# A vision-transformer layer with routed experts on one core: middle groups written out, first rounds reordered, weight load in quarters, shift products spread, routing one slot later

## The chip, the cores and the metric

The kernel runs on one core of one Trainium2 chip. The metric is device time in microseconds (us): 1822.97 us for the kernel before, the median of three runs (1819.29 to 1828.12).

## What is computed

64 images of 3 x 224 x 224 are cut into 196 patches of 768 numbers, and each patch becomes a token of 192 numbers. Then comes attention with 12 heads of 16 (rotary positions on half of each head), a residual, and a feed-forward part in which each token goes to one of 4 experts:

```python
h = patchify(x) @ W.T + b                                  # 64 x 196 x 192
h = h + attention(layernorm(h))                            # 12 heads, softmax over 196 keys
z = layernorm(h)
top = argmax(z @ Wg + bg)                                  # one of 4 experts for a token
h = h + gelu(z @ W1[top] + b1[top]) @ W2[top] + b2[top]    # 192 -> 768 -> 192
```

## The kernel before, in words

**Two phases.** Phase 1 (lines 310 to 1334) does everything up to the routing and stores each token's row in HBM, with lists of the tokens of each expert. Phase 2 (from line 1336) gathers 128 tokens of one expert at a time, 101 tiles, and does the expert's two products. Engines run programs of their own and meet by semaphores.

**Groups, images, slots.** Phase 1 takes 16 groups of GI = 4 images; a group is 7 tiles of 112 tokens. An image has 12 slots, one for each head. In a slot TensorE (PE) makes `scores` of a head five slots ahead (line 681, into one of two `s_bank`), then `scores_T` of its own head (line 701), then the slot's jobs. VectorE (DVE) takes the maximum of each `scores` bank (`row_max`, line 1037); PE may make head H of `scores` when the maxima of the heads up to H - 2 are done. ScalarE (ACT) takes the exponential of `scores_T` (line 899), and after every four heads PE multiplies by V (`pv`, line 714). Jobs run beside this and share three PSUM banks, `work`, in turn: making the next group's tiles (patch product, norm, QK product, rotary, split in three bf16 parts), finishing the image before (divide, output product, residual), the gate's logits (`D`), and the routing of the group before. The tables of slots at lines 82 to 92 set the order in each engine, and every engine walks the same lists.

**Routing.** On DVE the steps `hot` and `seen` come in slots 10 and 11 of a group's second image (i = 1). In the third image (i = 2) PE's `route` product (line 673) stands in slot 0, ahead of that slot's patch product, and DVE's `place` (line 1015) in slot 1. From slot 3 on GpSimd (POOL) writes the lists, one indirect DMA a tile.

**Bodies.** `all_bodies` (line 244) runs `prologue`, `first` (group 0), a loop of 7 turns with two `mid` groups in each (groups 1 to 14), `last` (group 15) and `tail`. Inside the loop the waits compare with values held in registers. SyncE (SP) has a loop of 6 turns of its own (line 552), and the last two groups written out.

**Prologue.** Round n of NT + 3 = 10 makes tile n's patch product, the norm of tile n - 1, QK of n - 2, and transposes and splits n - 3. Within a round DVE's order is: bias and statistics of tile n (`badd`, `bn`, `aggr`), `norm` of n - 1, then `first_less_hi` (line 1055) and `first_low` (line 1062) of n - 3. After round 3 DVE runs `prepare_rest` (line 1151): constants that are needed only later. From round 7 (`FIRST_SCORES`) four heads of image 0 are made in each round.

**Stacking.** The split parts of an image go through HBM to their places in `qst` and `kst`: `stack` (line 479) on SP issues 6 DMAs, waits until they have landed and issues 12 more. PE's first `scores` of an image waits for them (line 686). In group 0 SP also loads the experts' first weights and fills the lists (`prepare_phase2`, line 458). The row maxima are put into two rows of `qst` by two DMAs from ACT's queue (`shift`, line 854), for which `scores_T` of the next image waits (line 704).

**Second weights and shift products.** `load_w2` (line 529) issues all of the second weights, 2304 KB, ahead of `last`, and so ahead of `stack` of the group's fourth image. In the fourth image of `last`, slots 0 to 7, PE's `shift_w1` (line 789) makes eight products of 384 columns in `s_bank`, and DVE's `add_shift` (line 1172) adds each to the first weights in two instructions.

Of the kernel before, what the change touches and what calls it, by code (L numbers as in the profile page):

```python
# [44 lines left out]
NE, HID = 4, 768  # L45
# [6 lines left out]
GI = 4  # L52
# [37 lines left out]
ROUTE = ((1, "hot", 10), (1, "seen", 11), (2, "route", 0), (2, "place", 1))  # L90
# [48 lines left out]
def body_jobs(kind):  # L139

    if kind == "prologue":
        return [prologue_jobs(), [(0, "negmax", 0), (1, "trM", 0), (1, "shift", 0)]]
    if kind == "tail":
        return [jobs_of(0, False, (True, True, False), False), jobs_of(1, False, (False, True, True), False),
                jobs_of(2, False, (False, False, True), False),
                jobs_of(3, False, (False, False, True), False)]
    out = []
    for i in range(GI):
        first, last = kind == "first", kind == "last"
        done = (not (first and i == 0), not (first and i <= 1), not first)  # L150
        out.append(jobs_of(i, not last, done, not (last and i == 3)))
    return out


FIRST_SCORES = NT
WORK_JOBS = ("patchA", "trH", "qk", "trQ", "V", "trO", "trN", "wo", "trM", "route")
# [87 lines left out]
def all_bodies(eng, run):  # L244

    run(Body("prologue", 0, 0))
    run(Body("first", 0, 0))
    with eng.Fori(0, (NG - 2) // 2) as pair:
        run(Body("mid", pair * 2 + 1, 1, pair, pair))
        run(Body("mid", pair * 2 + 2, 0, pair + 1, pair))  # L250
    run(Body("last", NG - 1, 1))
    run(Body("tail", NG, 0))


def build(nc, xT, wtok, wqk, wv, wo, w1, b1, w2, btok, bqk, bv, bo, wg, bg, b2, rope_cos, rope_sin,
# [6 lines left out]
    with ExitStack() as whole:  # L262
# [31 lines left out]
        shift_written = sem("shift_written")  # L294
        shift_added = sem("shift_added")
# [14 lines left out]
        with ExitStack() as ctx:  # L310
# [120 lines left out]
            def _(sp):  # L431
# [67 lines left out]
                def run(bd):  # L499
# [29 lines left out]
                def load_w2():  # L529
# [3 lines left out]
                    sp.dma_start(w2_sb, w2).then_inc(loaded2, 16)  # L533
# [18 lines left out]
                with sp.Fori(0, (NG - 2) // 2 - 1) as pair:  # L552
# [4 lines left out]
                load_w2()  # L557
# [4 lines left out]
                sp.wait_ge(loaded2, 16)  # L562

            @block.tensor
            def _(pe):
# [160 lines left out]
                def do_jobs(bd, i, slot, image):  # L726
                    for job, arg in bd.jobs(i, slot):
# [20 lines left out]
                        elif job == "route":  # L748
                            route(bd, i, bd.finished(i, "route")[0])

                def run(bd):
                    groups_at[0] = bd.g
                    if bd.kind == "prologue":
                        for n in range(NT + 3):
# [17 lines left out]
                    for i in range(GI):  # L772
                        image = bd.g * GI + i
                        for slot in range(NH):
# [5 lines left out]
                            if bd.kind == "last" and i == GI - 1 and slot < 2 * NE:  # L780
                                shift_w1(slot)
# [7 lines left out]
                def shift_w1(n):  # L789
# [15 lines left out]
            def _(act):  # L805
# [66 lines left out]
                def run(bd):  # L872
                    if bd.kind == "prologue":
                        for n in range(NT + 3):
# [32 lines left out]
            def _(dve):  # L907
# [160 lines left out]
                def do_jobs(bd, i, slot, image, late=None):  # L1068

                    for job, arg in bd.jobs(i, slot):  # L1070
# [10 lines left out]
                        elif job == "trQ" and bd.kind == "prologue":  # L1081
# [13 lines left out]
                        elif job == "place":  # L1095
                            places_of(bd, i)
                        elif job == "negmax":
                            split_max(image + 1)

                def run(bd):  # L1100
                    if bd.kind == "prologue":
                        for n in range(NT + 3):
# [3 lines left out]
                            if n == 3:  # L1106
                                prepare_rest()
# [12 lines left out]
                    for i in range(GI):  # L1120
                        image = bd.g * GI + i
                        for slot in range(NH):
# [7 lines left out]
                            if bd.kind == "last" and i == GI - 1 and slot < 2 * NE:  # L1130
                                add_shift(slot)
# [19 lines left out]
                def prepare_rest():  # L1151

                    dve.tensor_copy(identb[:, :], ident[:, :]).then_inc(consts_set, 1)
# [4 lines left out]
                          wg_step, 3)  # L1158
                    chain(dve.tensor_tensor(shift_pick[:, :], ident[0:4 * NE, 0:NE], ident[0:4 * NE, NE:2 * NE],
# [7 lines left out]
                    dve.wait_ge(wqk_ordered, 2)  # L1167
                    dve.memset(onT[KC:KC + 1, :, :], 1.0).then_inc(consts_set, 1)
# [3 lines left out]
                def add_shift(n):  # L1172
# [3 lines left out]
                    dve.wait_ge(shift_written, n + 1)  # L1176
                    half, some = slice(f * HID // 2, (f + 1) * HID // 2), slice(64 * f, 64 * f + 64)
                    dve.tensor_tensor(w1a_sb[:, e, half], w1a_sb[:, e, half], s_bank[f][:, 0:HID // 2], ALU.add)
                    dve.tensor_tensor(w1b_sb[some, e, :], w1b_sb[some, e, :], s_bank[f][some, 0:HID // 2],
                                      ALU.add).then_inc(shift_added, 1)  # L1180
# [481 lines left out]
```

## Time and profile before

| | |
|---|---|
| median of 3 runs | 1822.97 us (1819.29 to 1828.12) |
| profiled execution | 1826.15 us, its span 1824.3 us |
| mean granted TensorE clock | 0.964 |
| busy: PE, PE weight loads, DVE, ACT, POOL | 1676.2, 1389.1, 1166.8, 826.1, 978.1 us |
| prologue, group 0 | to 87.1, 87.1 to 163.8 us |
| groups 1 to 14 (the loop) | 163.8 to 1246.2 us |
| group 15, tail and change of phase, phase 2 | 1246.2 to 1318.5, to 1356.5, to 1824.3 us |

Times in the trace count from the span's start. A group is taken from ACT's exponential of its first head to that of the next group's (for group 15 to its last head). A granted clock of 1.0 is 2.4 GHz, 0.5 is 1.2 GHz; a value between is a mean over a stretch at both levels. "issue" as what ended a wait means that nothing the profile shows ended it.

### The profile page before, as it was taken

How to read it: one execution, taken by the hardware profiler on the slowest of the kernel's cores; microseconds unless marked ns; L12 is line 12 of the kernel's file. 1: busy time of each engine (PE TensorE's matmuls, PEld its weight loads, DVE VectorE, ACT ScalarE, POOL GpSimd, SP SyncE). 2: the span in 40 equal slices, each digit the busy share in tenths (PEclk: the TensorE clock that was granted, in tenths of full speed). 3: DMA queues.
4: the chain of work that ended last, by engine and by line, in shares of the span. 5: the costliest groups of instructions: out<-in, count | busy, mean ns of one | idle time of the engine just before them, and what ended most of it. 6: DMA issues, size and time to landing. Idle time of an engine off the chain costs nothing. (4 is left out here: it accounts for less than half of the span.)

```text
span 1824.3 us, 50690 instructions
## 1 busy us (share of the span) xinstructions
PE 1676.2 (92%) x14254; PEld 1389.1 (76%) x14255; DVE 1166.8 (64%) x3765; ACT 826.1 (45%) x1916; POOL 978.1 (54%) x1537
## 2 busy tenths in 40 slices
PE   5699998999999999999999989998939999999999
PEld 4577777777777777778777777776529999999998
DVE  3466876878677677867868767776544444444443
ACT  1365655555455555555556555554312222222222
POOL 4254656556464555646556565562235555555554
PEclk9899999999999999999999999998659999999999
DMA  4454534435344444444434444434011111111111
GB/s 132 107 144 105 142 103 114 124 91 136 94 106 110 102 129 102 125 101 113 127 92 128 102 114 115 94 85 128 1 34 40 44 46 41 43 40 45 42 43 39
DMA packets 170136, 165.23 MB, mean 91 GB/s; under 512 B 122230, under 2 KB 139090, under 8 KB 169802
## 3 DMA queue, kind: packets, MB, share of 16 engines
q1 hardware_dynamic: 153514, 142.33, 31.0%
q0 software_dynamic: 13344, 19.74, 3.8%
q8 instruction: 105, 1.72, 0.4%
q10 hardware_dynamic: 3072, 0.61, 0.2%
q14 instruction: 101, 0.83, 0.2%
HBM read 113.43 MB, written 48.82 MB: 89 GB/s over the span
## 5 line engine op out<-in xcount | busy, mean ns | idle before, releaser
L1043 DVE TENSOR_REDUCE nmax<-s_bank 98x2 f32<-98x392 f32 x768 | 425.5, 562 | 233.6 <-PE s_bank L691 218.2
L899 ACT ACTIVATE prob<-st_bank 98x392 f32<-98x392 f32 x768 | 380.7, 496 | 412.9 <-PE st_bank L709 378.4
L691 PE MATMUL s_bank<-kst,qst 96*98 96x196 bf16 x1536 | 270.0, 259 | 44.1 <-DVE nmax L1043 24.6
L691 PEld LDWEIGHTS s_bank<-kst,qst 96*98 96x98 bf16 x1536 | 164.1, 126 | 144.7 <-DVE nmax L1043 73.1
L709 PE MATMUL st_bank<-qst,kst 98*98 98x196 bf16 x1536 | 257.6, 255 | 7.4 <-DMA qst<-nT 5.7
L1534 ACT ACTIVATE hT<-h_bank 128x768 f32<-128x768 f32 x101 | 81.8, 810 | 338.7 <-PE h_bank L1492 335.5
L1500 PE MATMUL y_bank<-x_sb,hT 128*128 x1212 | 214.1, 327 | 0.9 <-DVE y L1573 0.9
L1262 POOL TENSOR_TENSOR qkT<-qkT,part 96x448 f32<-96x448 f32 x105 | 108.3, 1032 | 194.3 <-ACT part L807 194.3
L1551 DVE TENSOR_SCALAR xn<-got 128x192 f32<-128x192 f32 x202 | 73.2, 403 | 192.8 <-DMA got<-token_rows,row_idx 192.6
L1500 PEld LDWEIGHTS y_bank<-x_sb,hT 128*128 128x128 f32 x1212 | 194.6, 191 | 1.6 <-issue 1.5
L709 PEld LDWEIGHTS st_bank<-qst,kst 98*98 98x98 bf16 x1536 | 157.7, 127 | 37.8 <-issue 24.1
L977 DVE CUSTOM_DVE_ANT_0 junk<-h,wg_sb 112x192 bf16<-112x192 f32 x448 | 181.7, 442 | 0.2
L721 PE MATMUL o_bank<-prob,v_sb 98*17 98x196 f32 x3072 | 174.7, 342 | 0.6 <-ACT prob L899 0.6
L612 PE MATMUL work<-wqk_sb,hnT 96*112 96x384 f32 x448 | 168.9, 500 | 5.6 <-ACT hnT L807 5.6
L1431 POOL DMA_INDIRECT got<-token_rows,row_idx x101 | 115.4, 1142 | 96.4 <-DVE hb L1556 74.9
L1447 POOL DMA_INDIRECT out_dram<-y,out_idx x101 | 105.5, 1044 | 110.1 <-POOL out_idx L1442 82.2
L1487 PE MATMUL h_bank<-xnT,w1a_now 128*128 128x128 f32 x1212 | 153.2, 277 | 1.2 <-ACT xnT L1526 1.2
L1487 PEld LDWEIGHTS h_bank<-xnT,w1a_now 128*128 128x128 f32 x1212 | 149.5, 193 | 2.1 <-ACT xnT L1526 2.0
L581 PE MATMUL work<-wtok_sb,x_sb 128*112 128x192 f32 x672 | 136.6, 341 | 8.8 <-DMA btok_sb<-btok_dram 8.8
L1284 POOL DMA_INDIRECT expert_lists<-tok_now,place_i x112 | 110.9, 991 | 40.9 <-issue 32.7
L587 PE MATMUL work<-wtok_sb,x_sb 128*112 128x192 f32 x672 | 129.2, 329 | 0.0
L1269 POOL TENSOR_TENSOR part<-qkT,part 96x448 bf16<-96x448 f32 x105 | 108.7, 1035 | 28.6 <-ACT part L807 28.2
(133 smaller groups left out, 2923.1 us busy)
## 6 DMA issues: line engine op xcount, KB each, us to landing
x_sb<-xT_dram SPq DMA_DIRECT2D x112, 336.0 KB, 3.4
parts<-part SPq DMA_DIRECT2D x384, 73.5 KB, 2.8
qst<-parts SPq DMA_DIRECT2D x384, 73.5 KB, 2.3
kst<-parts SPq DMA_DIRECT2D x384, 73.5 KB, 2.3
token_rows<-h SPq DMA_DIRECT2D x16, 594.1 KB, 4.7
x_sb<-w_dram SPq DMA_DIRECT2D x1, 2304.0 KB, 10.8
qst<-nT ACTq DMA_DIRECT2D x128, 4.6 KB
expert_lists<-tok_now,place_i POOLq DMA_INDIRECT x112
```

The costliest lines, as they stand in the source:

```text
L581: pe.matmul(bank[0:TP, 0:E], x_sb[:, t, j, :], wtok_sb[:, j, :], start=(j == 0), stop=False)
L587: mm = pe.matmul(bank[0:TP, 0:E], x_sb[:, t, j, :], wtok_sb[:, j, :], start=(j == 0), stop=(j == PJ - 1))
L612: mm = pe.matmul(bank[0:TP, 0:2 * E], hnT[0:KC + c, c, t * TP:(t + 1) * TP], wqk_sb[0:KC + c, c, :], start=(c == 0), stop=(c == 1))
L691: mm = pe.matmul(s_bank[hd % S_BANKS][0:QC, k * TOK:(k + 1) * TOK], qst[0:SK, f, s, k * QC:(k + 1) * QC], kst[0:SK, f, s, :], start=True, ...
L709: mm = pe.matmul(st_bank[hd % 2][0:QC, k * TOK:(k + 1) * TOK], kst[:, i, s, k * QC:(k + 1) * QC], qst[:, i, s, :], start=True, stop=True)
L721: mm = pe.matmul(o_bank[32 * q:32 * q + HD + 1, 0:TOK], v_sb[:, par, 2 * i + k, hd, :], prob[:, prob_of(i, hd), k, :], start=(k == 0), sto ...
L899: act.activation(prob[:, prob_of(i, slot), :, :], st_bank[slot % 2][0:QC, 0:2 * TOK].rearrange("p (k t) -> p k t", k=2), ACT.Exp, scale=fl ...
L977: ins = dve.tensor_tensor_reduce(junk[:, e, :], h2[:, par, t, 0:E], wg_sb[:, e, :], 1.0, 0.0, ALU.mult, ALU.add, logit[:, e, t:t + 1])
L1043: dve.tensor_reduce(nmax[:, :, stack_of(hd)], s_bank[hd % S_BANKS][0:QC, 0:2 * TOK].rearrange("p (k t) -> p k t", k=2), AX.X, ALU.max, neg ...
L1431: pool.indirect_dma_start(out=got[:, par, :], out_offset=None, in_=rows_d, in_offset=bass.IndirectOffsetOnAxis(ap=row_idx[:, par:par + 1]. ...
L1487: pe.matmul(h_bank[par][:, f, k * FT:(k + 1) * FT], w1a_now[:, par, j * 128:(j + 1) * 128], xnT[:, par, 0, :], start=(k == 0), stop=False)
L1500: mm = pe.matmul(y_bank[:, 0:E], hT[:, par, j, :], w2_sb[:, bass.ds(e, 1), j, :].rearrange("p e n -> p (e n)"), start=(j == 0), stop=(j == ...
```

## The change

1. `all_bodies` and SP's program run the middle groups from a Python loop: all 14 are written out in every engine's program, and their waits compare with constants.
2. The prologue has 11 rounds (`ROUNDS`). In a round `norm` of n - 1 stands first, and the new job `less` (DVE's subtraction), `mid` and `low` belong to tile n - 4, while the transpose `trQ` stays at n - 3. The first scores come from round 8 on.
3. `prepare_rest` is cut in three, after rounds 2, 4 and 5.
4. The second weights are loaded in quarters, one in each image of `last`; the first stands behind `stack` of the fourth image.
5. The shift products become a job `adjust` in slots 2 and 4 of each image of `last`, in the `work` banks.
6. `route` and `place` move from slots 0 and 1 to slots 1 and 2 of the third image.

```diff
-ROUTE = ((1, "hot", 10), (1, "seen", 11), (2, "route", 0), (2, "place", 1))
+ROUTE = ((1, "hot", 10), (1, "seen", 11), (2, "route", 1), (2, "place", 2))
+ROUNDS = NT + 4
-    for n in range(NT + 3):
-        stages = ((("patchA", "patchB", "badd", "bn", "aggr"), n), (("norm", "trH"), n - 1),
-                  (("qk",), n - 2), (("trQ", "mid", "low"), n - 3))
+    for n in range(ROUNDS):
+        stages = ((("norm",), n - 1), (("patchA", "patchB", "badd", "bn", "aggr"), n), (("trH",), n - 1),
+                  (("less", "mid", "low"), n - 4), (("qk",), n - 2), (("trQ",), n - 3))
...
+        jobs = jobs_of(i, not last, done, not (last and i == 3))
+        if last:
+            jobs += [(slot, "adjust", 2 * i + f) for f, slot in enumerate(ADJUST_SLOTS)]
+        out.append(sorted(jobs, key=lambda job: job[0]))
-FIRST_SCORES = NT
+FIRST_SCORES = NT + 1
+ADJUST_SLOTS = (2, 4)
...
-    with eng.Fori(0, (NG - 2) // 2) as pair:
+    for pair in range((NG - 2) // 2):
         run(Body("mid", pair * 2 + 1, 1, pair, pair))
         run(Body("mid", pair * 2 + 2, 0, pair + 1, pair))
...
+                        if bd.kind == "last":
+                            sp.dma_start(w2_sb[:, i], w2[:, i]).then_inc(loaded2, 16)
                         if i == 2 and bd.kind != "first":
                             store_rows(g - 1, 1 - bd.parity)
...
-                with sp.Fori(0, (NG - 2) // 2 - 1) as pair:
+                for pair in range((NG - 2) // 2 - 1):
...
-                load_w2()
+                wait_x_read()
...
-                            if bd.kind == "last" and i == GI - 1 and slot < 2 * NE:
-                                shift_w1(slot)
...
-                    wait(pe, shift_added, n - 1)
-                    pe.matmul(s_bank[f][:, 0:HID // 2], shift_of[:, e, :],
+                    bank, written = begin(bd, i, "adjust", n)
+                    pe.matmul(bank[:, 0:HID // 2], shift_of[:, e, :],
                               shift_rows[:, f * HID // 2:(f + 1) * HID // 2],
-                              start=True, stop=True).then_inc(shift_written, 1)
+                              start=True, stop=True).then_inc(written, 1)
...
-                            if n == 3:
-                                prepare_rest()
+                            if n in (2, 4, 5):
+                                prepare_rest(n)
...
+                    if n == 2:
+                        dve.tensor_copy(identb[:, :], ident[:, :]).then_inc(consts_set, 1)
+                        dve.wait_ge(wqk_ordered, 2)
+                        dve.memset(onT[KC:KC + 1, :, :], 1.0).then_inc(consts_set, 1)
+                    elif n == 4:
+                        prepare_gate()
+                    else:
+                        prepare_shift()
```

`prepare_gate` holds the three steps on the gate's weights, `prepare_shift` the steps on `shift_pick`, `shift_of` and `one_at`. `wait_x_read` is `load_w2` without its DMA.

## Rows read from the trace of the kernel before

**Rows 1.** The page, part 1: busy time of each engine

```profile
PE 1676.2 (92%) x14254; PEld 1389.1 (76%) x14255; DVE 1166.8 (64%) x3765; ACT 826.1 (45%) x1916; POOL 978.1 (54%) x1537
```

**Rows 2.** Windows by group: window, length, busy time by engine, PEclk, DMA share, GB/s

```profile
163.80:239.40 75.60, 72.46 (x652) 57.84 (x651) 57.80 (x194) 43.85 (x109) 46.99 (x73) 1.00 0.47 121
239.40:317.20 77.80, 72.41 (x650) 57.46 (x649) 57.60 (x193) 43.91 (x109) 45.82 (x72) 1.00 0.45 113
...
471.60:552.30 80.70, 77.56 (x654) 61.42 (x654) 57.90 (x194) 43.93 (x107) 43.61 (x70) 0.94 0.43 105
...
1093.00:1170.50 77.50, 74.36 (x654) 58.99 (x654) 57.91 (x194) 43.82 (x107) 43.61 (x70) 0.98 0.43 107
```

**Rows 3.** Waits, whole span: us in total, times, longest

```profile
PE s_bank L691 <- issue: 14.7, 6, 3.0
```

**Rows 4.** Waits again: PE's route product, whole span

```profile
PE work L677 <- DVE seen L1000: 19.3, 15, 6.1
```

**Rows 5.** Timeline of group 1, third image: start, us, engine, line, operation

```profile
199.84 0.33 PE L677 MATMUL work<-seen,tri 112*112 112x4 f32 x2 [0.94 <-DVE seen L1000]
200.31 1.02 DVE L1043 TENSOR_REDUCE nmax<-s_bank 98x2 f32<-98x392 f32 x2
202.12 0.15 DVE L1024 TENSOR_TENSOR start<-work,places 112x4 f32<-112x4 f32 x1
203.73 0.17 DVE L1034 CAST place_i<-place 112x7 int32<-112x7 f32 x1
206.95 0.37 DVE L940 TENSOR_SCALAR hn<-h,mv,rstd 112x192 f32<-112x192 f32 x1
207.90 0.36 PE L602 MATMUL work<-ident,hn 112*96 112x112 f32 x2
```

**Rows 6.** Windows of prepare_rest and of three rounds behind it, columns as Rows 2

```profile
31.60:38.20 6.60, 0.00 (x0) 0.02 (x1) 5.66 (x15) 0.00 (x0) 0.18 (x1) 0.78 0.04 5
38.20:58.80 20.60, 11.96 (x55) 8.51 (x56) 6.75 (x15) 6.96 (x15) 8.88 (x18) 0.91 0.29 75
```

**Rows 7.** Timeline of the prologue, one round on DVE

```profile
45.92 0.35 DVE L940 TENSOR_SCALAR hn<-h,mv,rstd 112x192 f32<-112x192 f32 x1
51.06 0.62 DVE L1065 TENSOR_TENSOR part<-qkT,part 96x448 bf16<-96x448 f32 x1 [0.64 <-ACT part L807]
52.59 0.35 DVE L940 TENSOR_SCALAR hn<-h,mv,rstd 112x192 f32<-112x192 f32 x1
```

**Rows 8.** Timeline: first stacks on SP's queue, and PE's wait for one

```profile
45.18 3.88 SPq L490 DMA_DIRECT2D parts<-part  x6
59.99 3.84 SPq L490 DMA_DIRECT2D parts<-part  x6
151.12 0.42 PE L691 MATMUL s_bank<-kst,qst 96*98 96x196 bf16 x2 [2.04 <-DMA kst<-parts]
```

**Rows 9.** Timeline of group 15: the load, the shift DMAs, PE's two waits

```profile
1248.91 0.58 SPq L533 DMA_DIRECT2D x_sb<-w_dram  x1
1253.75 1.50 ACTq L861 DMA_DIRECT2D qst<-nT  x2
1261.72 0.56 PE L709 MATMUL st_bank<-qst,kst 98*98 98x196 bf16 x2 [4.54 <-DMA qst<-nT]
1271.75 0.56 PE L691 MATMUL s_bank<-kst,qst 96*98 96x196 bf16 x2 [2.27 <-DMA kst<-parts]
```

**Rows 10.** Windows in group 15, same columns as Rows 2

```profile
1246.20:1257.20 11.00, 10.20 (x114) 7.47 (x114) 9.76 (x37) 7.02 (x18) 2.07 (x3) 1.00 0.78 253
...
1262.30:1280.00 17.70, 15.36 (x113) 11.12 (x111) 10.92 (x42) 7.38 (x18) 0.00 (x0) 0.60 0.33 87
...
1294.80:1318.50 23.70, 23.63 (x104) 11.56 (x104) 12.34 (x38) 6.55 (x16) 5.86 (x7) 0.57 0.01 1
```

**Rows 11.** Groups by line: the shift products and one of their two additions

```profile
L797 PE MATMUL s_bank<-shift_rows,shift_of 16*128 16x384 f32 x16 | 11.3, 802 | 0.0
L1178 DVE TENSOR_TENSOR w1a_sb<-w1a_sb,s_bank 128x384 f32<-128x384 f32 x8 | 4.4, 553 | 7.5 <-PE s_bank L797 7.5
```

More of the change, by code:

```diff
@@ L150, in body_jobs @@
         done = (not (first and i == 0), not (first and i <= 1), not first)
-        out.append(jobs_of(i, not last, done, not (last and i == 3)))
-    return out
-FIRST_SCORES = NT
-WORK_JOBS = ("patchA", "trH", "qk", "trQ", "V", "trO", "trN", "wo", "trM", "route")
+        jobs = jobs_of(i, not last, done, not (last and i == 3))
+        if last:
+            jobs += [(slot, "adjust", 2 * i + f) for f, slot in enumerate(ADJUST_SLOTS)]
+        out.append(sorted(jobs, key=lambda job: job[0]))
+    return out
+FIRST_SCORES = NT + 1
+ADJUST_SLOTS = (2, 4)
+WORK_JOBS = ("adjust", "patchA", "trH", "qk", "trQ", "V", "trO", "trN", "wo", "trM", "route")
 WORK_BANKS = 3
@@ L753, in run @@
                     if bd.kind == "prologue":
-                        for n in range(NT + 3):
+                        for n in range(ROUNDS):
                             do_jobs(bd, 0, n, 0)
@@ L873, in run @@
                     if bd.kind == "prologue":
-                        for n in range(NT + 3):
+                        for n in range(ROUNDS):
                             do_jobs(bd, 0, n, 0)
@@ L1080, in do_jobs @@
                             norm(bd, arg)
-                        elif job == "trQ" and bd.kind == "prologue":
+                        elif job == "less":
                             first_less_hi(bd, i, arg)
@@ L1101, in run @@
                     if bd.kind == "prologue":
-                        for n in range(NT + 3):
+                        for n in range(ROUNDS):
                             do_jobs(bd, 0, n, 0)
@@ L1129, in run @@
                             do_jobs(bd, i, slot, image, late=True)
-                            if bd.kind == "last" and i == GI - 1 and slot < 2 * NE:
-                                add_shift(slot)
                 dve.memset(o_bank[:, :], 0.0).then_inc(o_cleared, 1)
@@ L1149, in prepare_product, with prepare_rest, prepare_gate @@
                                             [TP, NT * 2 * 4, HC])).then_inc(tables_made, 1)
-                def prepare_rest():
-                    dve.tensor_copy(identb[:, :], ident[:, :]).then_inc(consts_set, 1)
+                def prepare_rest(n):
+                    if n == 2:
[6 more added lines that the diff above has]
+                        prepare_shift()
+                def prepare_gate():
                     chain(dve.tensor_reduce(wg_mean[:, :], wg_sb[:, :, :], AX.X, ALU.add), wg_step, 1)
@@ L1166, in prepare_rest, with add_shift @@
                     dve.tensor_tensor(one_at[:, :], ident[:, 0:1], ident[:, 64:65], ALU.add).then_inc(pick_step, 1)
-                    dve.wait_ge(wqk_ordered, 2)
-                    dve.memset(onT[KC:KC + 1, :, :], 1.0).then_inc(consts_set, 1)
                 dve.wait_ge(wtok_loaded, 32)
-                def add_shift(n):
+                def add_shift(bd, i, n):
                     e, f = n // 2, n % 2
@@ L1175, in add_shift @@
                         dve.wait_ge(w1_loaded, 16 * 5 * NE)
-                    dve.wait_ge(shift_written, n + 1)
+                    bank, read, _ = reader(bd, i, "adjust", n)
                     half, some = slice(f * HID // 2, (f + 1) * HID // 2), slice(64 * f, 64 * f + 64)
-                    dve.tensor_tensor(w1a_sb[:, e, half], w1a_sb[:, e, half], s_bank[f][:, 0:HID // 2], ALU.add)
-                    dve.tensor_tensor(w1b_sb[some, e, :], w1b_sb[some, e, :], s_bank[f][some, 0:HID // 2],
-                                      ALU.add).then_inc(shift_added, 1)
+                    dve.tensor_tensor(w1a_sb[:, e, half], w1a_sb[:, e, half], bank[:, 0:HID // 2], ALU.add)
+                    dve.tensor_tensor(w1b_sb[some, e, :], w1b_sb[some, e, :], bank[some, 0:HID // 2],
+                                      ALU.add).then_inc(read, 1)
                 def tile_table():
```

14 lines of the change are left out of this document (8 added, 6 removed).

## Prediction

> **What bounds the kernel.** I read the page first: PE is busy for 1676.2 us of 1824.3 [rows 1]. The windows by group say where it isn't: a middle group lasts 75.60 us with PE busy for 72.46 at full clock [rows 2], so the loop is bound by PE, and what can be won there are PE's waits and lost clock. The list of waits then names two that recur: one with no releaser ("issue") at the loop's back edge, 14.7 us in 6 [rows 3], and one before the route product, 19.3 us in 15, of which 6.1 belong to the tail [rows 4]. The timeline shows the two places outside the loop: the prologue, where DVE and then SP's stacks hold PE up [rows 6 to 8], and group 15, where PE waits for two DMAs and then works at half clock [rows 9, 10]. Phase 2 is untouched.
>
> The sum is made against the profiled execution, 1826.15 us (span 1824.3 and 1.85 around it); the median of the runs lies 3.2 us lower.
>
> **Part 1, groups written out.** Groups 1 to 14 take 1246.2 - 163.8 = 1082.4 us. One that follows no back edge and holds none takes 75.6; 14 of those would take 1058.4. The 24.0 us between are the back edges (77.8 in such a group [rows 2], 14.7 us of plain waiting in all [rows 3]) and groups with a lower clock: 80.7 at 0.94, and 77.5 at 0.98 just behind a back edge [rows 2]. Written out, the six waits go. One spell of low clock in the 80.7 group has no wait over 1 us in front of it, so I leave 2 us for such a spell: **-22**. Register arithmetic goes too, but I cost it at nothing: PE's waits on "issue" in this place are the six and no others, and the work of PE's matmuls covers it. SP's loop stalls as well, hidden by PE's queue of work. Bounds: -14.7 (the waits alone) and -24.
>
> In the Trainium skill, Runtime: NRT & Kernel Launch, section Instruction fetch mechanics, a taken branch whose target lies outside the two pages held forces a fetch, and crossing into the next page in a straight line is mostly hidden. By that rule the waits of [rows 3] are the fetch and the straight line has none, which leaves the term at the -22 above; had the rule's second half been wrong, the last rival below holds.
>
> **Part 6, later routing.** PE stands 0.94 us before `route` [rows 5], 14 times. With `route` a slot later it would start the patch product 0.94 earlier, at 198.9, and be through by about 200.0. But next comes `scores` of the seventh head, which needs the maximum of the fifth, and DVE makes that after `seen` and the residual: the first of the two reductions at 200.31, done about 200.85 [rows 5]. PE then waits 0.85 us there, and `route` (0.4 us of PE) follows it; the wait has changed its name from `seen` to `nmax`, and PE's next step is where it was, within 0.1 us. DVE meanwhile loses: after slot 1's maximum it now waits about 1 us for slot 2's scores, and only then does `place` (202.12 to 203.90, 1.8 us [rows 5]). What follows on DVE is late by about 0.9, the norm of 206.95 too, and PE's transpose of it, at 207.90 with 0.58 us to spare [rows 5], comes 0.3 to 0.4 late. POOL's recip of that tile is late by the same, its first list DMA stands behind it anyway. I take **+0.3 x 15 = +4.5**. Bounds: all 0.94 won 14 times, -13.2, and the full 0.9 lost 14 times, +12.6.
>
> **Parts 2 and 3, the prologue.** A round there is one serial circle: `norm`, transposes, two copies on ACT, `less`, `mid`, `low`, and back to `norm`: 45.92 to 52.59, 6.67 us [rows 7], while PE is busy for 11.96 us in three rounds, 4.0 a round [rows 6]. `prepare_rest` adds a hole of 6.6 us with PE at 0.00 [rows 6]. In the new order `norm` waits for nothing in its round and the split lags one round, so rounds can go at PE's pace; laid out at 4.0 to 4.2 us each from 16.2, where PE now ends its second patch product, round 5's patch product starts at about 28.4. The gate's three steps (2.1 of the hole's 5.7 us) end near 31.9 and hold the fifth `norm` by 1.9 us. Then bias, statistics, `less`, `mid`, `low` of tile 1 follow in 3.3 us: 35.2. The 1.4 us memset in round 2 falls where DVE has to wait for PE, the shift preparation where SP is late. **What is late next** is SP. Its first stack starts when tile 1 is split: 45.18 now, 35.5 then. From there SP goes stack behind stack, 14.8 us each [rows 8], through the weights and fills of group 0, to the stack for which PE waits at 151.12 [rows 8]. All that moves by 9.7 and no more, however early PE is; PE gets new waits for stacks in group 0, and a lower clock in them costs nothing until the last. After that one I count 0.2 for clock: **-9.5**. Bounds: -5 (the gate steps or a late DMA hold tile 1) and -12.
>
> **Part 4, quarters.** The 2304 KB at 1248.91 stand before the parts of the last stack and beside ACT's two DMAs of 1253.75, which land for PE at 1261.72; the stack lands at 1271.75 [rows 9]. PE loses 4.54 and 2.27 us. With the stack first it starts at 1248.9, its second half ends near 1263, landing near 1265; PE, at about 1266 by then, needn't wait. The quarters go out from 1263 on; the second ACT pair, near 1268, may see the end of three quarters: up to 1 us. The weights aren't needed before 1366, so their own time is covered.
> In the Trainium skill, DMA: Bandwidth & Descriptors, section Rules for kernel authors, the full rate wants 1 MiB or more in one DMA, which speaks against quarters of 576 KB. No row has such a quarter; by that rule they end somewhat later, and the sum stays as it is.
>
> **Part 5, shift products.** Now they stand in the fourth image: eight products, 11.3 us of PE in all [rows 11], mostly at half clock, and that image takes 23.70 us at a clock of 0.57 with PE busy for 23.63 [rows 10]. In each image there will be two: 1.7 us of PE at full clock (11.3 / 8 = 1.4 each now, mostly at half clock, so a little over 0.8) and 2 x 1.1 = 2.2 us of DVE [rows 11], which is already busy for 9.76 of 11.00 [rows 10].
> **Group 15 together.** Image 0: 11.0 + 2.2 = 13.2. Image 1: the same with the routing steps, 14. Image 2, with 5 heads of scores fewer: 12. Image 3 without six of its eight products: 12.5 at full clock. I expect full clock through three images (PE busy over 0.85, as in [rows 10]'s first window) and half of it lost within the fourth: +4. That is 56 for 72.3: **-16**. Bounds: -22 (full clock on into the tail) and +3 (half clock from image 1 on: 13 + 3 x 20.8).
>
> **Sum.** -22 + 4.5 - 9.5 - 16 = -43, or 1783 us for the profiled execution. The next median should lie a little under such a figure, as this one does: **1781 us**.
>
> **Rivals.**
> 1. *The clock stays low in group 15.* Its middle is thin work for PE, and at 1262 to 1280 the clock was 0.60 [rows 10]. Then only the two waits go, -6.8 in place of -16: 1790. For: the fourth image is slow although PE never waits. Against: the clock was 1.00 up to the first wait [rows 10], and both long waits go. Chance 0.24.
> 2. *The prologue gives little*, since tile 1's split or the stack's landing is held by something that these rows don't show: -2 in place of -9.5, 1789. For: SP's chain is tight. Against: its start follows the split within 0.2 us. Chance 0.09.
> 3. *Everything is won:* the route wait goes whole (-13), the clock holds (-22), -24 in the loop: -68.5, about 1757. For: waits of 0.94 are real. Against: DVE's maximum at 200.85. Chance 0.10.
> 4. *Slower: the straight line stalls as the back edge does.* PE's code for 14 groups has to be fetched; if about six times in a group PE stood for 2.4 us (14.7 / 6), that is 84 x 2.4 = +200 us. It decides from 0.5 us a time on, where it eats the other gains. Against: group 0 and the tail end of the program are straight line already and show no wait on "issue" in [rows 3] beyond the six. Chance 0.03.
>
> The forecast as described has 0.54. A measurement of this kernel can tell about 0.5%, 9 us, from no change. Range: 1764 (clock kept, half of the route wait won) to 1799 (rival 1 and a lean prologue). Only rival 4 is slower; two misses together make "same": faster 0.95, same 0.03, slower 0.02.
>
> **What would show it.** No PE wait on "issue" over 1 us between 100 and 1250; middle groups all alike near 75.9; in the third image a PE wait of 0.8 on `nmax` where `seen` was; SP's first parts near 35.5 and PE waits on `kst` in group 0, the last ending near 141.5; no PE wait over 1 us for `qst<-nT` in group 15, its clock at 1.0 for some 40 us, and 56 us for the group. The prediction fails if groups take over 77 us without a back edge, or if SP's first stack starts after 41.

## The result

| | before | after |
|---|---|---|
| median | 1823.35 us (1817.41 to 1835.15, 8 runs) | 1812.86 us (1804.95 to 1816.34, 8 runs) |
| profiled execution, span | 1826.15, 1824.3 | 1813.55, 1811.7 |
| start of group 0, start of group 1 | 87.1, 163.8 | 71.1, 155.3 |
| groups 1 to 14 | 1082.4 | 1075.6 |
| group 15 | 72.3 | 76.6 |
| behind it | 505.8 | 504.2 |

The ratio is 0.9931, 95% interval 0.9906 to 0.9956: faster by some 10 to 13 us (8 to 17 by the interval), where 42 were forecast, and outside the range of 1764 to 1799. By stages the profile gives -8.5 (prologue and group 0; forecast -9.5), -6.8 (groups 1 to 14; forecast -22 + 4.2), +4.3 (group 15; forecast -16) and -1.6 behind it. So two stages hold the miss. The windows of the changed kernel (same columns as [rows 2]):

```profile
155.30:233.30 78.00, 72.49 (x652) 57.59 (x651) 57.41 (x194) 44.08 (x109) 46.73 (x73) 1.00 0.46 117
233.30:310.00 76.70, 72.42 (x652) 57.61 (x651) 58.24 (x194) 43.92 (x108) 44.02 (x71) 1.00 0.46 111
1153.90:1230.90 77.00, 72.40 (x651) 57.39 (x650) 58.54 (x195) 44.20 (x109) 44.17 (x71) 1.00 0.35 83
...
1230.90:1247.50 16.60, 15.25 (x120) 10.21 (x120) 12.46 (x43) 7.12 (x19) 2.07 (x3) 0.80 0.40 100
1247.50:1268.80 21.30, 20.54 (x116) 12.72 (x116) 14.05 (x51) 7.33 (x18) 1.09 (x2) 0.50 0.46 149
1268.80:1290.10 21.30, 19.96 (x112) 12.96 (x112) 11.29 (x39) 7.11 (x18) 2.79 (x4) 0.50 0.00 0
1290.10:1307.50 17.40, 16.95 (x92) 9.85 (x92) 6.76 (x29) 6.52 (x17) 5.94 (x7) 0.50 0.01 2
```

Two things are to be seen. The middle groups are all alike but for the first, with PE busy as before (72.4), but they last 76.4 to 76.9 and not 75.6 [rows 2]. And three of the four images of group 15 run at a clock of 0.50 with PE busy almost throughout, the first at 0.80; before, the first one had 0.95:

```profile
1246.20:1262.30 16.10, 10.79 (x118) 8.06 (x119) 11.49 (x43) 7.02 (x18) 3.02 (x5) 0.95 0.68 206
```

The list of PE's waits, whole span:

```profile
PE s_bank L697 <- DVE nmax L1049: 32.3, 71, 1.9
...
PE work L648 <- DVE h L926: 15.9, 14, 1.1
```

PE's waits on "issue" [rows 3] are gone, and those of `route` [rows 4] but for the tail's. In their place stands one that was not there: `trO` (L648) waits 14 times for `badd` (L926). The timeline of a third image shows it, first PE, then DVE (line numbers are 6 higher than before in this part):

```profile
270.20 0.37 PE L697 MATMUL s_bank<-kst,qst 96*98 96x196 bf16 x2 [0.89 <-DVE nmax L1049]
270.41 0.33 PE L715 MATMUL st_bank<-qst,kst 98*98 98x196 bf16 x2
270.58 0.28 PE L683 MATMUL work<-seen,tri 112*112 112x4 f32 x2
...
272.56 1.14 PE L593 MATMUL work<-wtok_sb,x_sb 128*112 128x192 f32 x6
273.54 0.33 PE L697 MATMUL s_bank<-kst,qst 96*98 96x196 bf16 x2
273.71 0.33 PE L715 MATMUL st_bank<-qst,kst 98*98 98x196 bf16 x2
275.18 0.53 PE L648 MATMUL work<-ident,oT 128*98 128x128 f32 x3 [1.14 <-DVE h L926]
```

```profile
272.21 0.57 DVE L1049 TENSOR_REDUCE nmax<-s_bank 98x2 f32<-98x392 f32 x1 [1.03 <-PE s_bank L697]
272.69 0.15 DVE L1030 TENSOR_TENSOR start<-work,places 112x4 f32<-112x4 f32 x1
...
273.51 0.20 DVE L1035 TENSOR_REDUCE place<-place 112x7 f32<-112x28 f32 x1
273.75 0.17 DVE L1039 TENSOR_SCALAR tok_now<-tok_now 112x7 int32<-112x7 int32 x1
273.95 0.92 DVE L1040 CAST place_i<-place 112x7 int32<-112x7 f32 x1
274.78 0.34 DVE L926 TENSOR_TENSOR h<-work,btok_sb 112x192 f32<-112x192 f32 x1
```

The wait of 0.89 on `nmax` is the one forecast, and DVE's wait of 1.03 for slot 2's scores too. What the forecast did not have is behind them. The three `work` banks go round: `trO` takes the bank of slot 0's patch product, which is free when `badd` has read it, and `badd` now stands behind all of `place`. And the last step of `place` takes 0.92, not 0.17. POOL's timeline for the same stretch shows what ran beside it:

```profile
273.81 1.03 POOL L1277 TENSOR_TENSOR qkT<-qkT,part 96x448 f32<-96x448 f32 x1 [2.05 <-ACT part L813]
```

The cast starts 0.14 behind this subtraction and ends 0.03 behind its end; so it is in each of the 14 middle groups. The group of all these casts (min, median, max in ns):

```profile
L1040 DVE CAST place_i<-place x16: 170/911/918, 197.2 to 1325.6; 112x7 int32<-112x7 f32 x16
```

In group 15 the two DMA waits of [rows 9] are gone, and PE's waits there name no DMA. But the clock fell at 1241.0 and came back only at 1350.2, 109 us later: the 66 us to the end of the group, and then the tail, in which PE has little to do. What PE did ahead of the fall, in windows:

```profile
1230.90:1235.00 4.10, 4.10 (x41) 2.73 (x42) 3.58 (x13) 2.63 (x7) 2.07 (x3) 1.00 0.44 114
1235.00:1239.00 4.00, 3.33 (x32) 1.76 (x32) 3.89 (x13) 2.08 (x6) 0.00 (x0) 1.00 0.46 109
1239.00:1243.00 4.00, 3.41 (x31) 2.14 (x32) 3.43 (x15) 1.14 (x4) 0.00 (x0) 0.75 0.24 62
```

DVE is full in 1235 to 1239 (3.89 of 4.00: maxima, `divide`, two adds of the new job), and PE stands 1.05 us at 1239.53 for `on` of that late `divide`. No wait in the group is longer.

### The profile page after: what moved, and what is told of

It reads as the page before. It is cut to its first block and busy times, and to the rows that moved or that the text cites. A ratio compares the mean times of both kernels' runs of the same rounds, so it can differ in the third digit from the quotient of the medians.

```text
span 1811.7 us, 45445 instructions
## 1 busy us (share of the span) xinstructions
PE 1673.9 (92%) x14254; PEld 1384.4 (76%) x14255; DVE 1170.1 (65%) x3765; ACT 827.6 (46%) x1916; POOL 973.2 (54%) x1537
## 5 line engine op out<-in xcount | busy, mean ns | idle before, releaser
L1049 DVE TENSOR_REDUCE nmax<-s_bank 98x2 f32<-98x392 f32 x768 | 421.0, 556 | 238.6 <-PE s_bank L697 226.2
L1446 POOL DMA_INDIRECT got<-token_rows,row_idx x101 | 110.2, 1091 | 93.6 <-DVE hb L1571 54.6
L587 PE MATMUL work<-wtok_sb,x_sb 128*112 128x192 f32 x672 | 131.1, 332 | 8.9 <-DMA btok_sb<-btok_dram 8.9
L593 PE MATMUL work<-wtok_sb,x_sb 128*112 128x192 f32 x672 | 128.4, 327 | 0.0
```

Of the source, the lines that this page charges most:

```text
L587: pe.matmul(bank[0:TP, 0:E], x_sb[:, t, j, :], wtok_sb[:, j, :], start=(j == 0), stop=False)
L593: mm = pe.matmul(bank[0:TP, 0:E], x_sb[:, t, j, :], wtok_sb[:, j, :], start=(j == 0), stop=(j == PJ - 1))
L1049: dve.tensor_reduce(nmax[:, :, stack_of(hd)], s_bank[hd % S_BANKS][0:QC, 0:2 * TOK].rearrange("p (k t) -> p k t", k=2), AX.X, ALU.max, neg ...
```

## The experiments

Every kernel was timed against the kernel before on its own chip; ratios are to that one, with the 95% interval. Stage times are from the profiled execution, one for each kernel. "Spell" stands for a stretch at half clock, "back edge" for the jump back at the end of a turn of the loop.

| kernel | median us | ratio | groups 1 to 14 | group 15 |
|---|---|---|---|---|
| b1_groups | 1813.4 | 0.9919 (0.9889 to 0.9949) | 1067.3 | 67.2 |
| b2_prologue | 1812.1 | 0.9921 (0.9890 to 0.9952) | 1079.6 | 71.7 |
| b3_route | 1848.4 | 1.0124 (1.0087 to 1.0161) | 1099.9 | 69.4 |
| a1_route_back | 1802.0 | 0.9852 (0.9817 to 0.9888) | 1059.8 | 76.1 |
| c4_badd_first | 1816.0 | 0.9870 (0.9807 to 0.9933) | 1075.4 | 76.8 |
| f1_badd_between | 1801.7 | 0.9877 (0.9810 to 0.9944) | 1063.8 | 69.0 |
| f2_no_cast | 1802.7 | 0.9869 (0.9804 to 0.9933) | 1064.8 | 74.9 |
| c1_shift_img3 | 1805.6 | 0.9833 (0.9778 to 0.9888) | 1072.5 | 69.0 |
| c2_whole_w2 | 1810.6 | 0.9865 (0.9810 to 0.9919) | 1064.8 | 76.1 |
| c3_fill | 1792.6 | 0.9760 (0.9705 to 0.9814) | 1065.9 | 56.3 |
| d1_fill_shift3 | 1804.5 | 0.9842 (0.9805 to 0.9879) | 1070.8 | 72.3 |
| d2_fill_whole | 1805.7 | 0.9873 (0.9805 to 0.9942) | 1064.6 | 60.1 |
| e1_only_fill | 1804.7 | 0.9879 (0.9805 to 0.9953) | 1074.7 | 59.7 |
| d3_fill_route | 1777.4 | 0.9702 (0.9662 to 0.9742) | 1055.6 | 56.2 |
| d5_fill_stack | 1801.6 | 0.9791 (0.9719 to 0.9863) | 1062.8 | 76.4 |
| e4_patch_first | 1774.4 | 0.9704 (0.9669 to 0.9738) | 1055.7 | 56.2 |

### One part at a time

b1 takes only the two loops of the change, b2 only `ROUNDS`, the new round order and the cut `prepare_rest`, b3 only the `ROUTE` line. a1 is the changed kernel with

```diff
-ROUTE = ((1, "hot", 10), (1, "seen", 11), (2, "route", 1), (2, "place", 2))
+ROUTE = ((1, "hot", 10), (1, "seen", 11), (2, "route", 0), (2, "place", 1))
```

> The kernel before with only the middle groups written out. Theory R: groups 1 to 14 at 75.6 each, 1058 for 1082, no PE wait on issue over 1 us between 100 and 1250: -24 for the groups less what a spell of low clock costs (2), so 1801 us, 0.988 of the kernel before. Theory F (the straight line costs 1.5 us in each third image): 14 groups at 77.1, -3, so 1820 us, 0.998.

> The kernel before with only the new order of the first rounds. SP's first parts at about 35.2 in place of 45.2, start of group 1 8 to 9.5 us earlier, everything behind it unchanged: 1823.4 - 8.5 = 1815 us, 0.9953 of the kernel before. Rival (the gain of the prologue is met by a clock that falls elsewhere, since PE waits differently in group 0): less than 4 us, over 0.998.

> The kernel before with only route and place a slot later. Theory R: the third image of every group 1.5 us longer, group without a back edge 77.1 for 75.6, about 15 x 1.5 = +22 us: 1845 us, 1.012 of the kernel before. Theory of the prediction (0.3 a group): 1828 us, 1.0025. Theory F: as the prediction, no more than +5.

> The changed kernel with route and place back in slots 0 and 1 of the third image. Theory R (the later routing costs 1.5 us a group: the residual's neighbour, the patch bias badd, now stands behind place on DVE, and trO waits for the bank that badd frees): the third image of groups 1 to 14 goes from 20.78 to 19.3 us, a group from 76.8 to about 75.4, the kernel to 1812.9 - 21 = 1792 us, 0.983 of the kernel before. Theory F (the 1.5 us come from the straight line, not from the routing): the third image stays at 20.8, the PE wait of 1.14 at trO goes but the image is as long, 1812 us, 0.994. Group 15 may also change by its clock; in either theory I expect it at 72 to 77 us.

b3 is slower by 1.2%, as theory R had it: groups without a back edge at 77.1 to 77.6 but for two with a spell of half clock, those with one at 79.2 to 79.9. a1 gives 15.8 us back in the 14 groups, 1059.8 for 1075.6, third images 19.5 for 20.8. The straight line is not to blame: b1 has ten groups of 75.1 to 75.5 (`161.60:237.10` below) and no wait of PE on "issue" in these 14 groups. But it has also four groups of 77.1 to 78.7, each with a spell that starts 1.2 to 1.6 us behind the end of the wait for `seen`:

```profile
161.60:237.10 75.50, 72.39 (x652) 57.77 (x652) 57.31 (x194) 43.90 (x109) 46.48 (x73) 1.00 0.47 121
...
1150.20:1228.90 78.70, 75.25 (x649) 59.58 (x648) 57.49 (x194) 43.86 (x109) 44.36 (x71) 0.96 0.33 78
```

Such a spell in a1, PE's wait and the window around it:

```profile
569.31 0.33 PE L683 MATMUL work<-seen,tri 112*112 112x4 f32 x2 [0.85 <-DVE seen L1006]
568.00:572.00 4.00, 3.15 (x22) 2.59 (x26) 3.03 (x10) 0.86 (x3) 3.39 (x7) 0.80 0.46 123
```

b1's ratio, 0.9919, lies between its two theories (0.988 and 0.998); b2's, 0.9921, is a little better than its forecast of 0.9953.

b2 starts group 1 at 151.9. Three kernels with the old order start it at 161.6 to 170.0, the 15 with the new one (the changed one among them) at 151.9 to 165.6; the five of these over 161 have a spell of 14 to 17 us late in group 0, at a wait for the stack of the sixth image that ends at 143 to 147.

### What the later routing costs

c4 puts one instruction, `badd`, ahead of `place`; f1 puts it between the reduction L1035 and the last two steps (and skips it in its old place, not shown); f2 lets the reduction write `place_i` itself and has `tok_now` as the first step of `place` (that move is not shown).

```diff
# c4
-ORDER = ("maxima", "route", "v", "make", "finish", "add", "d", "list")
+ORDER = ("maxima", "v", "make", "route", "finish", "add", "d", "list")
# f1, in places_of, behind the reduction to place1
+                    if i == 2 and ("badd", 4) in bd.jobs(i, 2):
+                        add_btok(bd, i, 4)
...
# f2, in places_of
...
-                    step(dve.tensor_reduce(place1[:, :], place[:, :, :].rearrange("p e t -> p t e"), AX.X, ALU.add))
+                        step(dve.tensor_reduce(place_i[:, par, :], place[:, :, :].rearrange("p e t -> p t e"), AX.X,
+                                               ALU.add))
-                    dve.tensor_copy(place_i[:, par, :], place1[:, :]).then_inc(placed, 1)
+                    dve.sem_inc(placed, 1)
```

> The changed kernel (route in slot 1, place in slot 2) with one instruction of DVE moved in the third image of each group: badd ahead of the seven steps of place. Theory R: what the later routing cost is trO's wait for the bank that badd frees. The wait of 1.14 goes, the third image falls from 20.78 to about 19.5, a group from 76.8 to 75.5, the kernel from 1812.9 to 1793, 0.984 of the kernel before. Rival D (the cost is DVE's general lateness behind place, whatever bank it is): the wait moves to divide and trN, the image stays over 20.4, 1808 or more, 0.992.

> The changed kernel with badd between the fifth and the sixth step of place, so behind the reduction and ahead of tok_now and the cast place_i. DVE waits for nothing new there (the patch product is through at 273.70, the reduction ends at 273.71). Theory P (the collision of the cast with POOL's subtraction delays badd, and trO waits for badd's bank): the wait of 1.14 at trO falls to 0.1 to 0.2, the cast still takes up to 0.9, the group from 76.8 to 75.9. Rival D (DVE as a whole is a microsecond late, as in c4_badd_first): another wait comes in its place, the group at 76.5 or more.

> The changed kernel with the cast of place taken away (the reduction writes whole numbers itself) and tok_now as the first step of place in place of the sixth. Theory P: nothing of place meets POOL's subtraction, place ends at about 273.95 in place of 274.87, trO's wait falls from 1.14 to 0.2 to 0.3, the group from 76.8 to 75.7 to 75.9, the kernel from 1812.9 to about 1799, 0.987 of the kernel before. Rival D: the group at 76.5 or more, since DVE's late start (a wait of 1.03 for slot 2's scores) is the whole cost.

c4 refuted the bank as the whole cause. `trO`'s wait went (0.11 left), but DVE now waited 0.96 us for the patch product ahead of `badd`, its `norm` came late, and PE's transpose of it waited 0.56; the group stayed at 76.8. With f2 the group falls to 76.1, with f1 to 75.7 to 76.3; in f1 the collision is still there, on `tok_now` (0.79 in the median), but behind `badd`. The timed ratios of c4, f1 and f2 (0.987 to 0.988) don't tell the three apart, so this rests on the times of the 14 groups in one profile of each. c4's DVE:

```profile
278.58 0.36 DVE L926 TENSOR_TENSOR h<-work,btok_sb 112x192 f32<-112x192 f32 x1 [0.96 <-PE work L593]
...
279.24 0.49 DVE L1033 TENSOR_TENSOR place<-seen,start 112x28 f32<-112x28 f32 x1
```

f2's waits of PE:

```profile
PE work L648 <- DVE h L926: 6.1, 14, 0.4
```

1.14 a group became 0.44, and the group lost 0.7, as much as the cast had been stretched (0.91 - 0.17); but f2 takes the whole cast away. So of the 1.3 us that a group lost at equal clock (76.7 for 75.4), 0.7 is put down to the collision. Some 0.6 stay in f1 as well, where `trO` no longer waits; that they are DVE's late start behind the two waits is what is left over, and no run takes that alone away. In b3 the same POOL subtraction meets the cast in seven groups and the step ahead of it, `tok_now`, in the other seven:

```profile
210.74 1.02 DVE L1033 TENSOR_SCALAR tok_now<-tok_now 112x7 int32<-112x7 int32 x1
211.79 0.17 DVE L1034 CAST place_i<-place 112x7 int32<-112x7 f32 x1
...
210.70 1.03 POOL L1262 TENSOR_TENSOR qkT<-qkT,part 96x448 f32<-96x448 f32 x1 [2.04 <-ACT part L807]
```

In the Trainium skill, Advanced Engine Details and Errata, section VectorE Performance Modes, a note says that the Vector engine's second SBUF port is shared with GpSimd, and that GpSimd's instructions and two-port Vector instructions block each other. The rows agree, for the two steps that have one source and lie in SBUF on both sides; that these ran in a two-port mode no row shows. Nor is it such steps alone: in c4 the addition of `place` that has two sources, above, runs beside the same subtraction and takes 0.49 us in place of 0.19, in all 14 middle groups.

### What holds the clock in group 15

All of these but e1 stand on a1. c1: the eight shift products in the fourth image again. c2: one whole load of w2 again. c3: a doubled product in `last`. d1 and d2 are c3 with c1's and with c2's edit. e1 is the changed kernel with c3's edit alone.

```diff
# c1, d1
-            jobs += [(slot, "adjust", 2 * i + f) for f, slot in enumerate(ADJUST_SLOTS)]
+            jobs += [(slot, "adjust", slot) for slot in range(2 * NE) if i == GI - 1]
# c3, d1, d2, e1, in scores_T
-                    for k in range(2):
+                    for k in (range(2) if image < B - GI else (0, 1, 0, 1)):
```

> The changed kernel with the routing back in slots 0 and 1, and all eight shift products in the fourth image of group 15 again (slots 0 to 7); quarters of w2 kept. Theory S (the two adds of 1.1 us in each image hold DVE, divide comes late, PE waits, and that costs the clock at the start of the group): the clock stays at 1.0 through image 0 and the group takes 60 to 64 us in place of 76.0, so about 1788 us, 0.978 of the kernel before. Rival Q (the clock falls in this group whatever stands in it, since it has few products): 74 us or more, 1802 us, 0.985.

> The changed kernel with the routing back in slots 0 and 1, and one whole load of w2 ahead of group 15 in place of the quarters; two shift products in each image kept. The waits for qst<-nT and kst come back at the start of image 1 (2 to 4.5 us each). If the clock is low in any case as in the changed kernel, PE has no slack for them: group 15 at 80 to 83 in place of 76.0, 1807 us, 0.988. If the quarters themselves are what costs the clock, it stays at 1.0 up to the waits and the group takes 70 to 72: 1797 us.

> The changed kernel with the routing back in slots 0 and 1, and in group 15 each of the 48 pairs of scores_T matmuls issued twice into the same bank with the same data: 0.33 us more of PE at full clock per head, 4 us an image. Theory G (the clock falls because PE's work is thin behind its waits): the clock stays at 1.0 in most of group 15, images of 14 to 17 us, the group at 60 to 66 in place of 76.0, about 1790 us, 0.979. Rival (the clock falls as before): 48 x 0.66 us at half clock = 32 us longer, the group at 105, 1830 us.

> As c3_fill (routing in slots 0 and 1, doubled scores_T in group 15), with the eight shift products in the fourth image again. Tells what the spreading of the shift products is worth when the clock is held. Theory G (only the clock mattered): images of about 12.7, 14, 11.8 and 16 to 18 us, the group at 55 to 57 as in c3_fill (56.2), so the same time as c3_fill within 2 us. Rival (the forecast's reason: eight products in one image are worse by themselves): the fourth image over 20 us, the group at 60 or more.

> As c3_fill, with one whole load of w2 ahead of group 15 in place of the quarters. Tells what the quarters are worth when the clock is held. By the forecast's term PE waits 4.5 and 2.3 us in front of image 1 and its kst: the group at 63 in place of 56.2. If those waits also cost the clock: 68 or more. Rival (the doubled matmuls have moved PE past the landing of the DMAs): 56 to 58.

> The changed kernel as it is, with nothing but the doubled scores_T matmuls in group 15. Theory G: the clock stays at 1.0 through group 15, which takes 56 to 60 us in place of 76.6, as the forecast had it for the change (56); groups 1 to 14 stay at 76.8 each; the kernel at 1812.9 - 18.5 = 1794 us, 0.984 of the kernel before. Rival (in c3_fill the earlier routing was needed too): the clock falls at the start of the group or in its third image, the group over 70, 1807 us or more.

c3 tells most. PE does 96 matmuls more in group 15 (94 in the records) and the group takes 20 us less:

```profile
1231.50:1246.30 14.80, 14.19 (x144) 10.24 (x144) 12.39 (x42) 7.35 (x18) 2.07 (x3) 1.00 0.38 100
1246.30:1262.50 16.20, 13.83 (x143) 9.79 (x143) 14.56 (x54) 7.28 (x17) 0.94 (x2) 1.00 0.73 222
1262.50:1276.50 14.00, 13.17 (x139) 9.69 (x138) 11.10 (x39) 7.04 (x17) 2.80 (x4) 1.00 0.01 2
1276.50:1287.70 11.20, 10.95 (x115) 7.59 (x112) 6.02 (x26) 6.30 (x15) 5.93 (x7) 1.00 0.02 2
```

The clock stays at 1.0. The doubling also changes the waits: the longest for `on` is now 0.4, for 1.05, and the longest of all is one of 0.87 on `nmax`, without a fall. Whether the fuller work or the shorter waits hold the clock c3 doesn't separate.

In c1 the first image is 11.3 us at 1.00, in d1 12.6 at 1.00. With two products in it and no doubled work, five of six profiles (the changed kernel, a1, c2, c4, f2) lost the clock in that image. The sixth is f1: it has the same wait, and its first image stays at 1.00.

```profile
1226.36 0.51 PE L657 MATMUL work<-ident,on 98*96 98x98 f32 x4 [1.05 <-DVE on L953]
1217.70:1232.50 14.80, 12.53 (x120) 8.17 (x120) 12.94 (x44) 6.98 (x18) 2.07 (x3) 1.00 0.36 92
```

So the two products put the clock at risk there, and the wait alone doesn't settle it; f1 lost it in the second image, behind a wait of 0.97 for `on`. In c1 later a wait of 2.3 for `qst<-nT` and one of 1.6 for `kst` come, and the fourth image takes 24.1 at 0.56. The group is 7 us shorter than a1's, and the timed ratios (0.9833, 0.9852) don't tell the two apart; neither theory had 69.0. In c2 both theories missed: at half clock the waits that the quarters were to remove don't come back (0.7 at most), and the group is 76.1 with either load. d1 missed theory G's number and met the rival's: its clock held for two images (12.6 and 16.3 us), fell in the third (0.80), and the fourth with eight products and doubled work took 28.8 at 0.52. So, as far as one profile shows, the spreading has a worth of its own where the clock is at risk. With the whole load, d2, the group is 60.1 in the profile, with a spell in the second image that starts behind a wait of 1.58 for `qst<-nT`; none of the three numbers written down for d2 is met.

e1 answers for the changed kernel: 59.7 for 76.6 in the profile. But of its four timed executions (its median is over all of them) two look as if they held the clock (1790.3 and 1796.7 us, mean clock 0.981 and 0.978) and two as if they did not (1812.7 and 1814.1, at 0.967 and 0.964); d2's split in the same way (1785.6 and 1795.7, 1815.7 and 1817.2). e1's interval reaches the changed kernel's 0.9931. The doubled products help, they don't secure it.

### Fillers at the waits of the middle groups

```diff
# d3, in route, ahead of the wait for seen
+                    for _ in range(2):
+                        pe.matmul(bank[0:TP, 0:TP], tri[:, :], ident[0:TP, 0:TP], start=True, stop=True)
# d5, in scores, ahead of the wait for the stacks of images 2 to 4
+                            for _ in range(8):
+                                pe.matmul(s_bank[0][0:QC, 0:E], ident[:, 0:QC],
+                                          wtok_sb[:, 0, :], start=True, stop=True)
```

d3 is c3 with the first edit. d5 has both, and in it PE's wait for the row maxima stands ahead of the fillers. e4 is d3 with c4's `ORDER` (the patch product ahead of `route`, both in slot 0).

> As c3_fill, with two idle matmuls (112x112, into route's own bank) on PE ahead of its wait for seen, where PE stands 0.85 us in the third image of each middle group. Theory G (the spells of low clock in the middle groups start at that wait, since PE is thin there): no spell between group 1 and group 15, 14 groups at 75.5 = 1057 us in place of 1065.9, the kernel at 1784 us. Rival (spells come whatever PE does there): still 2 to 5 spells of 1.6 to 3.3 us each, 1062 to 1072 us for the 14 groups.

> As d3_fill_route, with eight idle matmuls on PE (1.6 us) ahead of its waits for the stacks of images 2, 3, 4 (first rounds and group 0). Theory G: PE waits there 2 to 7 us for SP's stacks, and the spells of low clock behind these waits put group 0 at 83 to 94 us; with the matmuls the spell behind the last of them goes, start of group 1 at 152 to 155 us in place of 155 to 166, so 0 to 8 us faster than d3_fill_route. Rival (waits of 4 us cost the clock in spite of 1.6 us of work in front of them): start of group 1 at 158 or later, no gain or a loss of 1 to 4 us.

> As d3_fill_route, with the first patch product of the third image ahead of route on PE in slot 0 (and badd ahead of place where they share a slot, which they don't here: place stays in slot 1). Theory R: DVE is what holds this stretch, so the 0.85 us wait for seen goes and the next one, on nmax, is 0.6 to 0.9: 0 to 0.3 us a group, the 14 groups at 1052 to 1056 us (1055.6 in d3_fill_route). Rival (the wait was PE's own and useful work hides it): 14 x 0.8 = 11 us less, 1044 us.

d3 bears theory G out: no spell in the middle groups, each at 75.0 to 75.6, and group 15 at 1.00 in all four images. Its four executions lie within 1775.5 and 1782.6; its interval and c3's overlap.

```profile
161.70:1217.30 1055.60, 1018.83 (x9157) 813.60 (x9156) 802.07 (x2703) 613.93 (x1500) 621.50 (x996) 1.00 0.45 111
```

d5 starts group 1 at 155.7, but a spell in group 1 (80.7 us) and one from the third image of group 15 take more than that back: no gain. Its fillers stand ahead of the scores of the third to fifth image; the late wait of group 0 is that of the sixth, which has none, so a filler there stays untested. It also has one spell at the wait for `seen` (at 800.9), in spite of the filler, so d3's and e4's freedom from spells is what two profiles show and no guarantee. e4 removes the wait for `seen` and gains nothing in the 14 groups (1055.7): PE waits on `nmax` 70 times for 57 in d3, 2.9 us more in all, so DVE sets the pace there, as the forecast had argued. d3 and e4 beat both kernels, by 2.3% the changed one (0.9702 / 0.9931); whether e4 is better than d3 these runs don't tell.

## Why the prediction was wrong

**Part 1, groups written out: the mechanism right, the size mostly too high.** The six waits went, and -22 stands against -22.6 (a1 against before) and -15.1 (b1). The 2 us left for a spell of low clock were too few in most: seven kernels written out, with the early routing and no filler at `route`, took 1059.8 to 1072.5 us for the 14 groups, mean 1066.5, which is -15.9, where 1055.6 are possible. In the Trainium skill, Runtime: NRT & Kernel Launch, section Instruction fetch mechanics, crossing into the next page in a straight line is mostly hidden. PE agrees, with no wait on "issue" in these groups. In the changed kernel ACT has 7 of 0.8 to 2.4 us there, for 16 of 1.7 to 3.6 before; that they are fetches no row shows.

**Part 6, later routing: the step that failed first.** The argument on `nmax` was right to 0.04 us, and that DVE meets `place` a microsecond late too. "+0.3 x 15" stopped at PE's transpose of the norm. The term overlooked that `place` also pushes back the release of a PSUM bank, and that a shift in time can bring two instructions together that share more than a semaphore. At equal clock it was +1.3 a group (76.7 for 75.4), +18 in 14 groups, beyond the upper bound of 12.6. Against that stands a gain that I hadn't seen either: with the late routing written out (the changed kernel, c4, e1, f1, f2) the middle groups had no spell of low clock, with the early one and no filler two to six. Net, a1 shows +15.8 and the mean of the seven +9.1.

**Parts 2 and 3, the prologue: the size nearly right, the last wait not the one forecast.** SP's first parts went out at 35.14 (forecast 35.5), and group 1 starts 8.5 earlier in this profile for 9.5. But the wait that was to end near 141.5, for the stack of the sixth image, didn't come. PE's last wait for a stack in group 0 was the one before, for the fifth image:

```profile
122.71 0.56 PE L697 MATMUL s_bank<-kst,qst 96*98 96x196 bf16 x2 [6.90 <-DMA kst<-parts]
```

The clock was low from 118.0 for 13.7 us, and PE came to the sixth image's scores only at 144.29, without a wait. So "a lower clock in them costs nothing until the last" failed, and that -8.5 came out near -9.5 is in part luck: over the 15 kernels the start of group 1 varies by 13.7 us.

**Part 4, quarters: the waits went, the gain didn't come.** The waits would not have been there at half clock (c2); at full clock, in d2, they come to 2.1 us and not 6.8. The four quarters landed in 6.1 us each, in the median, and nothing waited for them. Nor did they go out one in each image: SP ran ahead of PE and issued all four within 3.2 us, behind the last stack. What changed is the place of the load, hardly its division.

```profile
1247.89 1.53 SPq L523 DMA_DIRECT2D x_sb<-w_dram  x3
1250.14 0.33 SPq L554 DMA_DIRECT2D token_rows<-h  x1
1250.51 0.59 SPq L523 DMA_DIRECT2D x_sb<-w_dram  x1
```

**Part 5: the step that cost most.** "I expect full clock through three images." The clock fell in the first, rival 1's case, but earlier and for longer than it priced: 76.6 where it had some 65, beyond the upper bound of the term in all (+4.3 for +3). That c3 shows 56.3 for the forecast 56 once the clock is held is luck: its images take 14.8, 16.2, 14.0 and 11.2 with the doubled work in them, where 13.2, 14, 12 and 16.5 were forecast without it. f1's first image, at full clock and without doubled work, took 14.8 for 13.2, so that term was too small as well. What I misread is the warning in my own sum: two adds of 1.1 us to a DVE that was busy for 9.76 of 11.00 make PE wait, and with little work of PE beside such a wait the clock is at risk. In the Trainium skill, TensorE: Matmul & The Clock Gate, section A second HAM failure mode: psum-queue depth-cycling, one kernel's short idle moments between groups of matmuls were frequent enough for the clock to go back and forth. The fall at 1241.0 behind a wait of 1.05 agrees, the way back doesn't: the clock stayed at half for the rest of the group.

## What to carry to other kernels

When one instruction is moved on an in-order engine, follow each instruction that it now stands in front of to what that one releases, PSUM banks included, and look at what the other engines run in the new place. When work is taken from PE or given to DVE in a stretch where PE has waits, price the stretch at both clock levels; a few matmuls of filler in front of the waits can be worth more than the waits. A gain in waits is real only at the clock at which they were measured.

## What was not expected of the hardware

- More work was faster: 96 matmuls more in group 15 took it from 76.1 (a1) to 56.3 us.
- Once at half clock, PE stayed there for the 66 us to the end of group 15, although it was busy for 20.54 of 21.30 us in an image; half clock in itself made PE busy. The same wait of 1.05 us in the same place led to this in the changed kernel, and in f1's first image to no fall.
- Behind waits of some 0.85 us for `seen`, with PE busy for 3.15 of 4.00 us around one in a1, a spell of half clock started in two to six of the 14 middle groups, in a loop that is busy for 96% of its time.
- A DVE step of 28 bytes a partition took 0.91 to 1.02 us in place of 0.17 while POOL ran one subtraction; one that started 0.27 behind the subtraction's start took 0.79 (f1).
